# Waits for landed gathers on GpSimd in the edge stages of a graph network layer

### What does this kernel compute?

```python
def gat_conv(x, src, dst, edge_attr, W, att_src, att_dst, W_e, att_e, bias, n_nodes):
    xp = (x @ W).reshape(-1, Hh, C)                      # 8 heads of 32
    alpha = a_src[src] + a_dst[dst] + a_edge
    alpha = jax.nn.leaky_relu(alpha, NEG_SLOPE)
    m = jax.ops.segment_max(alpha, dst, num_segments=n_nodes)
    ex = jnp.exp(alpha - m[dst])
    denom = jax.ops.segment_sum(ex, dst, num_segments=n_nodes)
    alpha = ex / (denom[dst] + 1e-16)
    msg = xp[src] * alpha[:, :, None]
    out = jax.ops.segment_sum(msg, dst, num_segments=n_nodes)
    return out.reshape(n_nodes, Hh * C) + bias
...
h = gat_conv(jax.nn.relu(x), ..., W1, ...)
h = gat_conv(jax.nn.relu(h), ..., W2, ...)
x = x + (h + xn) + mix(xn)          # mix: a linear attention over all nodes
x = x + experts(layernorm(x))       # 2 of 6 experts for each node
```

### Which lines change?

In the edge stages GpSimd waits, ahead of tiles 0, 4, 8 and 12 of each group, until every gather issued before that tile has landed. The semaphore `rows{q}` rises by 16 with each gather that has landed.

```diff
                 pool.wait_ge(s["idx"], g + 1)
                 for k in range(GT):
-
+                    if k == 0 and g > 0:
+                        pool.wait_ge(s[f"rows{1 - q}"], 256 * ((g - 1) // 2) + 256)
+                    elif k % 4 == 0 and k > 0:
+                        pool.wait_ge(s[f"rows{q}"], 256 * (g // 2) + 16 * k)
                     pool.wait_ge(s["msg"], 16 * g + k + 1)
                     nc.gpsimd.indirect_dma_start(
                         out=rows[q][:, k, :], out_offset=None, in_=table[0:NP],
```

### What does the profiler show before the change?

One profiled execution on the slowest core, in us unless ns is written; L12 is line 12 of the kernel. 1 busy time (PEld: TensorE's weight loads), 2 busy tenths in 40 slices (PEclk: granted clock), 3 DMA queues, 4 the chain that ended last, 5 costly groups with the idle time before them and its releaser, 6 DMA issues. The chain is left out here.

```text
span 2991.1 us, 60054 instructions
## 1 busy us (share of the span) xinstructions
PE 2284.4 (76%) x15613; PEld 1905.2 (64%) x15614; DVE 2139.2 (72%) x6066; ACT 1171.3 (39%) x4747; POOL 2025.3 (68%) x2269
## 2 busy tenths in 40 slices
PE   5578878787877877857777777776777768499897
PEld 4466666666666666636666666665666647388786
DVE  7377877787777877527777777787777777666565
ACT  3244544444444444523333333333333336322222
POOL 4577777777777776367777777777777747166665
PEclk9789999999999999878888888888988979699999
DMA  8755656565555564145565656556656525545442
GB/s 254 211 159 164 172 157 174 153 170 170 159 166 168 161 174 138 52 137 169 168 180 155 181 159 178 171 167 173 179 160 181 146 82 185 140 150 163 126 122 90
DMA packets 282397, 475.71 MB, mean 159 GB/s; under 512 B 69124, under 2 KB 191644, under 8 KB 282116
## 3 DMA queue, kind: packets, MB, share of 16 engines
q0 software_dynamic: 96912, 288.68, 34.2%
q1 hardware_dynamic: 120884, 137.12, 15.7%
q10 hardware_dynamic: 64320, 46.56, 5.0%
HBM read 398.47 MB, written 75.78 MB: 159 GB/s over the span
## 5 line engine op out<-in xcount | busy, mean ns | idle before, releaser
L707 POOL DMA_INDIRECT e_rows<-table,e_idx x1664 | 1587.0, 954 | 568.6 <-issue 421.2
L1087 PE MATMUL e_ps_sum<-e_hot,e_msg 128*128 128x129 f32 x6656 | 1108.4, 303 | 215.5 <-DVE e_msg L747 202.1
L1087 PEld LDWEIGHTS e_ps_sum<-e_hot,e_msg 128*128 128x128 f32 x6656 | 910.4, 202 | 361.2 <-DVE e_msg L747 315.6
L942 ACT ACTIVATE acc<-e_ps_sum 128x256 f32 x1664 | 642.7, 386 | 1245.4 <-PE e_ps_sum L1087 1209.6
L747 DVE TENSOR_TENSOR e_msg<-e_rows,e_ps_pr 128x256 f32<-128x256 f32 x1664 | 655.4, 416 | 35.6 <-issue 2.3
L726 DVE TENSOR_TENSOR e_hot<-e_ps_pr,rel 128x512 f32<-128x512 f32 x416 | 285.7, 687 | 120.4 <-PE e_ps_sum L1087 115.4
L943 ACT ACTIVATE parts<-e_ps_sum 128x4 f32<-128x4 f32 x1664 | 281.9, 169 | 0.0
L1069 PE MATMUL e_ps_al<-e_dst_score,e_hotT 128*128 x3328 | 258.5, 177 | 4.1 <-DVE e_hotT L737 0.9
L1076 PE MATMUL e_ps_al<-ident,e_lr 128*128 128x128 f32 x104 | 41.4, 398 | 281.0 <-DVE e_lr L770 274.1
L1069 PEld LDWEIGHTS e_ps_al<-e_dst_score,e_hotT 128*128 128x128 bf16 x3328 | 218.9, 98 | 49.4 <-issue 5.5
L1076 PEld LDWEIGHTS e_ps_al<-ident,e_lr 128*128 128x128 f32 x104 | 16.5, 158 | 299.8 <-DVE e_lr L770 298.8
(11 more groups left out here) (370 smaller groups left out, 3432.6 us busy)
## 6 DMA issues: line engine op xcount, KB each, us to landing
e_relb<-rel_rows SPq DMA_DIRECT2D x104, 512.0 KB, 4.6
e_rows<-table,e_idx POOLq DMA_INDIRECT x1664
e_eattr<-in_edge_b SPq DMA_DIRECT2D x104, 128.0 KB
e_xT<-turned_x ACTq DMA_DIRECT2D x100, 128.0 KB, 3.9
e_xr<-in_x ACTq DMA_DIRECT2D x100, 128.0 KB, 4.0
node<-l_row SPq DMA_DIRECT2D x25, 512.0 KB, 3.1
table<-t_row SPq DMA_DIRECT2D x25, 276.0 KB, 3.9
table<-j_row SPq DMA_DIRECT2D x25, 276.0 KB, 2.5
```

Source lines behind the costliest of these rows:

```text
L707: nc.gpsimd.indirect_dma_start(out=rows[q][:, k, :], out_offset=None, in_=table[0:NP], in_offset=bass.IndirectOffsetOnAxis(ap=idx[:, q, k: ...
L942: nc.scalar.activation(acc[:, :, bass.ds(at[k], P)], ps_sum[(k + q) % 3][:, :, 0:P], ACT.Copy).then_inc(s["window"], 1)
L1087: op = nc.tensor.matmul(ps_sum[(k + q) % 3][:, a, 0:WIN], msg[:, k % RM, a * P:a * P + P], hot[:, q, k, :], start=(a == 0), stop=True, ski ...
```

### What were the times without the change?

| | |
|---|---|
| time, median of 3 runs | 2989.75 us |
| profiled execution: time, span | 2992.91 us, 2991.1 us |
| GpSimd busy | 2025.3 us, 68% |
| VectorE busy | 2139.2 us, 72% |
| TensorE matmul busy | 2284.4 us, 76% |
| ScalarE busy | 1171.3 us, 39% |
| GpSimd's DMA queue (q0) | 96912 packets, 288.68 MB, 34.2% of 16 engines |
| mean granted TensorE clock | 0.887 of full speed |

### What happened to the run time?

Slower: a run takes 32.7% more time than it did.

The changed kernel takes 3968.58 us (median of 10 runs, 3952.47 to 3974.69) against 2988.74 us before in the same session (10 runs). The ratio is 1.327, 95% interval 1.3244 to 1.3297.

What follows compares the result with a forecast made beforehand. The prediction took GpSimd's stream of gathers to bound the two edge stages; 2990 us plus 1242 for 414 waits less 65 given back made about 4165 us, with a range of 3985 to 4370.

Steps and rivals of the forecast that it cites:

- Bound by GpSimd's stream, nothing hidden elsewhere: Edge stages: GpSimd's gathers bound them at 20.6 us per group; the waits lie wholly on that stream, other engines have room.
- 414 waits at 3.0 us each, 1242 us: Edge stages, four waits per group: each adds about 3.0 us from a 3.1 us landing, 1242 us over both stages.
- 2.6 us at the least: Edge stages: low end of what one wait adds, giving 4000 us; the high end, 3.45 us, gives 4355.
- The 0.2 us for restarting GpSimd: At each wait: restarting GpSimd after the semaphore costs some 0.2 us, an estimate, while the 0.30 us gap is saved.
- the prediction's own sum: Whole kernel: 2990 + 1242 - 65, about 4165 us, with router and expert stages unchanged.
- 65 us given back: Edge stages: GpSimd's present waits (2145 less 1664 times 1.25) vanish inside the new ones, returning about 65 us.
- Still at 2990 us if gathers landed in time: Edge stages: gathers land before GpSimd is ready, the 414 waits are met when reached, time stays 2990 us; within 0.3%: 0.02.
- The clock: Edge stages: TensorE's granted clock may fall in pauses of some 11 us per group, but there is room for that.

### Why the prediction had the direction right and the size too high

**The main cause.** GpSimd's back-to-back gathers bound both edge stages, and the change makes GpSimd stand idle from the end of its newest gather until that gather has landed, four times in a group. The idle time ahead of gathers grew from 568.6 to 1552.2 us, and the two streams of gathers from 2144.9 to 3116.6 us, 972 of the 980 us measured. With as many waits at the same places, but on gathers long landed, the kernel took 2980.15 us against 2981.52 before, so the waiting instruction is free and the landing is the price.

**Bound by GpSimd's stream, nothing hidden elsewhere: right.** The prediction said that the waits lie wholly on the bounding stream and that VectorE and TensorE have room. A group went from 20.6 to 30.0 us (3116.6 / 104), and the gaps at the tiles without a wait kept their 0.30 us.

**414 waits at 3.0 us each, 1242 us: the step that failed.** The prediction read the landing at the two stage ends, where VectorE starts 2.82 and 3.36 us after the end of the last gather, took 3.1 us, and let a wait add 2.6 us at the least. A wait added 2.43 us on average (1008 / 414), below that bound. The usual gap ahead of tiles 4 and 8 is 2.12 us where 0.30 us was there before, so such a wait adds 1.82 us (1.96 on average, as some gaps are longer). The wait ahead of tile 0 adds 2.30 us. Only the one ahead of tile 12 went past the forecast, with 3.5 us on average. What was mis-sized is the landing itself: inside the stages of the changed kernel VectorE starts 1.88 us (median) after a group's last gather, not 3.1. The 0.2 us for restarting GpSimd, for which the prediction showed no source, was about right: 2.12 less 1.88 is 0.24 us. With the measured 1008 us for the waits and 36 us given back (below), the prediction's own sum comes to 2990 + 1008 - 36 = 3962 us.

Even in the changed kernel the stage ends read long: VectorE starts 2.85 and 3.13 us after the stage's last gather, against 1.80 to 1.96 us in all other groups. It is not a longer row of gathers: behind 16 back-to-back gathers the gap was 2.13 us, behind 4 of them 2.12 us, and with a wait ahead of every gather 2.11 us. It is not GpSimd leaving the stage either: held there until the landing, the two starts stayed at 2.93 and 3.05 us. The last two gathers of a stage themselves land late: with a wait ahead of every gather, GpSimd's gap behind the last but one was 2.84 and 2.85 us, the only ones above 2.43 among the 832 gaps ahead of tiles 8 to 15. These two are the gathers that the kernel fills up with index 0, so that 118 and 128 of their 128 rows are one and the same row of the table. The repeated row is the likely reason; no run changed it. So the prediction read its price from gathers that are unlike the other 830 of a stage.

The trace before held one better reading. Where VectorE waited inside the stages for a group's last gather (31 times in the first, 39 in the second), it started 2.1 to 5.3 us after that gather's end, with medians of 4.07 and 4.05 us. In 69 of these 70 cases the 512 KB broadcast of destination rows had been issued in the 5 us before that end, or just behind it. In the one case without it, the last group but one of the second stage, VectorE started 2.08 us after the end (2369.27 + 0.95):

```profile
2369.27 0.95 POOL L707 DMA_INDIRECT e_rows<-table,e_idx  x1 [0.30 <-issue]
...
2372.30 0.17 DVE L754 COPY e_idx<-src_sb 128x16 int32<-128x16 int32 x1 [1.27 <-DMA e_rows<-table,e_idx]
```

The Trainium skill, "DMA: Bandwidth & Descriptors", section "Anatomy of one DMA — SWDGE (gpsimd) path", gives a DMA from this engine about 2.0 us fixed plus bytes / 436e3, and lays most of the fixed part to the write receipt. For a gather of 141 KB (128 rows of 276 numbers, as the packets of 4416 bytes, four rows each, show; the 280 of the section on the kernel is a slip) that is an estimate of 2.3 us. The trace has 2.12 us from the end of the instruction to the next start and 3.06 us from its own start, so the estimate lies between the two; no run here shows what part the receipt has.

**What tile 12 pays more: not in the prediction.** There the gather that is waited for is in flight together with a 512 KB broadcast and smaller loads. The gap rose to medians of 4.33 and 3.37 us. It was longer the closer tile 11's gather followed the broadcast: a median of 4.41 us in the 34 cases where it ended 1 to 2 us after the broadcast's issue, and of 3.38 us in the 39 cases at 3 to 5 us. While they shared, the DMA engines were nearly full. The table of windows (length us, busy us of each engine, granted clock, DMA share, GB/s), first for such a landing, from the start of tile 11's gather at 1500.80 us, then for one ahead of tile 8:

```profile
1500.80:1505.00 4.20, 2.75 (x21) 2.46 (x20) 1.39 (x4) 1.67 (x9) 0.94 (x1) 1.00 0.92 259
...
1518.37:1520.49 2.12, 2.12 (x11) 1.24 (x10) 0.71 (x2) 0.08 (x1) 0.00 (x1) 0.85 0.27 73
```

With the broadcast cut to 32 KB the sum of these gaps fell from 397 to 309 us and the time to 3863.41 us; with the other loads and stores beside it cut to 8 partitions as well it fell to 233 us, and the time to 3797.81 us. So some 165 us of the 397 were contention, and that raised the average from 2.0 to 2.43 us per wait. It pulled the result towards the forecast by luck: without it the miss would have been larger.

**65 us given back: too much.** The prediction took GpSimd's idle time beyond 1.25 us per gather for waiting on messages that the new waits would swallow. 36 us came back. The idle time sat almost wholly in one gap, ahead of tile 1 of every seventh group, 2.4 to 5.8 us before and 2.23 to 2.26 us after, and it was shortened (by 24 us in all) but not removed; the other 12 us are shorter gather instructions. Releaser names such as "DVE e_msg" beside a gap of 0.30 us were no waits at all, since a gap put down to "issue" has the same 0.30 us.

**Still at 2990 us if gathers landed in time: rightly given little.** With as many waits on older gathers, all met when reached, the kernel did stay at 2980 us, but the newest gather had never landed in time: VectorE saw it 1.8 us or more after its instruction's end, and GpSimd was ready after 0.30 us.

**The clock.** TensorE's granted clock fell as the prediction allowed. The table of windows (length us, busy us of each engine, granted clock as a share of 2.4 GHz, DMA share, GB/s), first of the kernel before, then of the changed one, for the first edge stage:

```profile
120.00:1190.00 1070.00, 835.99 (x5979) 675.61 (x5980) 819.46 (x2449) 485.38 (x2155) 793.20 (x832) 0.93 0.58 165
```

```profile
120.00:1689.00 1569.00, 890.05 (x6006) 707.82 (x6006) 819.03 (x2448) 486.18 (x2165) 786.95 (x832) 0.78 0.40 112
```

TensorE was busy 78% of the stage before and 57% after (890.05 / 1569), and the granted clock is 0.93 and 0.78, a mean of stretches at 2.4 and at 1.2 GHz. The attention's wide matmul went from 722 to 920 ns on average. None of it is seen in the time: the streams' growth is made up by the four gaps of GpSimd, and TensorE waited 1202.2 us for the `e_lr` of VectorE behind the landings, 11.6 us in each group.

### What carries over to other kernels?

A wait for the newest transfer, set on the engine that issues the stream that bounds a stage, costs the time from the end of issuing to the landing, each time, however short or long the burst before it. The same wait on transfers issued five or more gathers earlier was free. The price has two parts, a bare one (here 2.12 us, less the 0.30 us gap that it replaces) and one for what else is in flight (here some 2.2 us more, a median, where a 512 KB broadcast had just been issued). A reading of a landing serves as the bare price only if nothing large is in flight beside it and if the transfer read is like the others: of the readings in the trace before, those at the stage ends (2.82 and 3.36 us) came from gathers that repeat one row, and those inside (2.1 to 5.3 us) had the broadcast beside them in 69 of 70 cases; the one without it, 2.08 us, was near the 1.88 us that VectorE showed later. If a buffer must be known to be full, wait on an older one.

### What did the runs show that was not expected?

- The gap for a gather's landing did not depend on how many had been issued back to back before the wait: 2.11, 2.12 and 2.13 us for 1, 4 and 16.
- A 512 KB broadcast, with the smaller loads behind it, stretched the gap from 2.12 to about 4.4 us. The mean over the stage, 40% busy DMA engines, hides this: in the 4.2 us around one such landing they were 92% busy.
- The last two gathers of each stage, with 118 and 128 of 128 rows the same, landed 0.7 to 0.9 us later than the usual gather. No run changed the rows.
- The wait ahead of tile 0, on the other buffer's semaphore, took 2.60 us against 2.12 in every run that had it, while VectorE had started on the same landing 0.72 us earlier. Why is open.
- Every seventh group, that is after 112 gathers, has a gap ahead of tile 1 of 2.2 to 5.8 us with or without the waits. No run looked for its cause.
